# Mixer's beginning: mup turned on TensorE, z weights unscaled, modulation rows 2 to 5 at the first heads, tables in the setup

### Which function is being tuned?

```python
mod = (silu(c) @ wmod).reshape(4, 6, 1, -1)            # rows 0..5: sa, ca, ga, sb, cb, gb
ga = (2 * (ga >= 0) - 1) * maximum(abs(ga), 0.25)      # row 2; gb, row 5, likewise
h = layernorm(x) * (1 + ca) + sa                        # rows 0 and 1 are needed first
proj = h @ W_in * mup                                   # mup: one factor per column
z, xBC, dt = split(proj)
xBC = silu(causal_conv4(xBC)); x, B, C = split(xBC)
dt = softplus(dt + dt_bias); decay = exp(-dt * exp(A_log))
y = scan(x, B, C, decay, dt) + D * x                    # 64 heads of 16, state of 128
g = y * silu(z)
g = g * rsqrt(mean(g * g) + 1e-5) * norm_w
x = x + ga * (g @ W_out)
h = layernorm(x) * (1 + cb) + sb                        # rows 3 and 4
x = x + gb * experts(h)                                 # 32 experts, 4 for each token
```

### What was edited?

The vector `mup` is loaded as 18 rows of 128 and turned to columns by one TensorE transpose, instead of a load of single elements. The z weights are no longer scaled and stored: units load the plain columns of `W_in`, the factor goes into tanh's scale (one instruction for each half of a pair), into the weights of the sum of squares (`sqw`) and into `nwc`. The loads of `wmod` 2 to 5 move behind the first load of x for unit 1, their matmuls from after step -9 to after step -1, and their rows on VectorE to steps 0 to 2, into `h2`. `tables()` runs before the steps. `W_out` is loaded one step earlier, and its scaling goes from VectorE (steps 0 to 3) to ScalarE (steps -2 to 5). ScalarE issues its later loads behind its first two activations.

```diff
 # sync
-                for i in range(2):
-                    sp.dma_start(zw[i], w_in[:, :, i * HID:(i + 1) * HID]).then_inc(s_zw[i], 16)
                 weight_load(2)
-                for j in range(2, 6):
-                    sp.dma_start(wm[j], wmod[j]).then_inc(s_wm[j], 16)
...
-                    if n in (-14, -13):
-                        sp.wait_ge(s_zscaled, 2 * (n + 15))
-                        for k in range(2):
-                            sp.dma_start(zw_d[2 * (n + 14) + k], zw[n + 14][:, :, k * UT:(k + 1) * UT]).then_inc(s_zw_d, 16)
+                    if -13 <= n <= -10:
+                        if n == -10:
+                            sp.wait_ge(s_mod, 2)
+                        sp.dma_start(wm[n + 15], wmod[n + 15]).then_inc(s_wm[n + 15], 16)
                     if n == -6:
+                        sp.dma_start(wout[:, :, :], w_out).then_inc(s_wo, 16)
+                    if n == 4:
                         sp.wait_ge(s_row, 1)
...
-                    if n == -5:
+                    if n == 5:
                         sp.wait_ge(s_rows, 64)
-                        sp.dma_start(wout[:, :, :], w_out).then_inc(s_wo, 16)
                         mod_load(0)
                         residual(0)
 # tensor
+                        if u == 0:
+                            pe.wait_ge(s_cols, 1)
                         pe.wait_ge(s_sq, 2 * (u + 1))
                         for k in range(8):
-                            last = nc.tensor.matmul(t[32 * (k % 4):32 * (k % 4 + 1), 0:P], ones[:, 0:32], sq[:, k, :],
+                            last = nc.tensor.matmul(t[32 * (k % 4):32 * (k % 4 + 1), 0:P], sqw[:, k, :], sq[:, k, :],
...
+                pe.wait_ge(s_const, 5)
+                pe.wait_ge(s_mupc, 16)
+                nc.tensor.transpose(bank[1][:, 0:8 + NCH], mup18[:, :], ident[0:8 + NCH, 0:8 + NCH]).then_inc(s_mupT, 1)
                 pe.wait_ge(s_silu_c, 1)
                 mod_rows(range(2))
...
-                    if n == -9:
+                    if n == -1:
                         mod_rows(range(2, 6))
 # scalar
-                        nc.scalar.activation(half[:, :, :].rearrange("p i t -> p (i t)"), t[:, :], ACT.Tanh,
-                                             scale=0.5).then_inc(s_th, 1)
+                        for side in range(2):
+                            j = 2 * tile[2] + side
+                            ins = nc.scalar.activation(half[:, side, :], t[:, side * UT:(side + 1) * UT], ACT.Tanh,
+                                                       scale=halfz[:, j:j + 1])
+                        ins.then_inc(s_th, 1)
...
+                    if -2 <= m < 6:
+                        if m == -2:
+                            act.wait_ge(s_wo, 16)
+                            act.wait_ge(s_scaled, 3)
+                        nc.scalar.activation(wout[:, m + 2, :], wout[:, m + 2, :], ACT.Copy,
+                                             scale=nwc[:, m + 2:m + 3]).then_inc(s_wout, 1)
 # vector
+                dve.wait_ge(s_mupT, 1)
+                link(nc.vector.tensor_copy(mupc[:, :], bank[1][:, 0:8 + NCH]))
+                mupz = mupc[:, 0:8]
+                link(nc.vector.tensor_scalar(halfz[:, :], mupz, 0.5, None, ALU.mult))
+                nc.vector.scalar_tensor_tensor(out=sqw[:, :, :], in0=b3(mupz, 32), scalar=1.0, in1=b3(mupz, 32), op0=ALU.mult,
+                                               op1=ALU.mult).then_inc(s_cols, 1)
                 for q in range(2):
                     stats(0, q)
...
-                link(nc.vector.tensor_scalar(nwc[:, :], nwc[:, :], 0.5, None, ALU.mult))
+                nc.vector.tensor_tensor(nwc[:, :], nwc[:, :], halfz[:, :], ALU.mult).then_inc(s_scaled, 1)
...
+                tables()
...
-                    if n in (-14, -13):
-                        scale_z(n + 14)
-                    if n in (-8, -7):
-                        mod_row(2 * n + 18)
-                        mod_row(2 * n + 19)
-                    if n == -6:
-                        tables()
-                    if 0 <= n < 4:
-                        scale_out(2 * n)
-                        scale_out(2 * n + 1)
+                    if 0 <= n < 3:
+                        for j in ((2,), (3, 4), (5,))[n]:
+                            mod_row(j)
```

More of the change, by code:

```diff
@@ L167, in mixer @@
 def mixer(nc, x, cT, wmod, w_in, w_out, convp, vecs, mup, nw, dcol, gwT,
-          mod_d, cum_d, zw_d, x2_d, h2_d, bank, ident, upto, ones, tv, ti):
+          mod_d, cum_d, x2_d, h2_d, bank, ident, upto, ones, tv, ti):
     place, tanhs, weights = plan_banks(), plan_tanh(), plan_weights()
@@ L184, in mixer @@
         cvp = sb("cvp", [P, NCH, TAPS + 1])
-        mupc = sb("mupc", [P, NCH])
+        mup18 = sb("mup18", [8 + NCH, P])
+        mupc = sb("mupc", [P, 8 + NCH])
+        halfz = sb("halfz", [P, 8])
+        sqw = sb("sqw", [P, 8, 32])
         nwc = sb("nwc", [P, 8])
@@ L238, in mixer @@
         h2T = soft
-        mod_at = {j: (slice(32 * (j % 2 if j < 2 else j - 2), 32 * (j % 2 if j < 2 else j - 2) + BATCH), int(j > 1))
-                  for j in range(6)}
+        mod_at = {0: (slice(0, BATCH), sb_b, 0), 1: (slice(32, 32 + BATCH), sb_b, 0)}
+        mod_at.update({j: (slice(32 * (j - 2), 32 * (j - 2) + BATCH), h2, 3) for j in range(2, 6)})
         wm = [yg[:, :, :, :].rearrange("p i (k a) t -> p (i k) (a t)", a=4)]
@@ L245, in mixer @@
         wm += [x_t[1][:, :, :].rearrange("p q (a n) -> p (q a) n", n=HID)]
[L246 to L249, removed]
+        wm += [wm[0]]
         mupd = cums[:, 0:HEADS]
@@ L257, in mixer @@
         s_mupc = sem("s_mupc")
+        s_mupd = sem("s_mupd")
+        s_mupT = sem("s_mupT")
+        s_cols_in = sem("s_cols_in")
         s_cvp = sem("s_cvp")
@@ L264, in mixer @@
         s_wdt = sem("s_wdt")
[L265 to L268, removed]
         s_wo = sem("s_wo")
@@ L359, in weight_load @@
                     else:
-                        src = zw_d[tile[2]]
+                        src = w_in[:, :, tile[2] * UT:(tile[2] + 1) * UT]
                     sp.dma_start(wring[i % TRIO][:, :, :], src).then_inc(w_ld[i % TRIO], 16)
@@ L417, in _ @@
                     u, s = divmod(n, STEPS)
-                    if n in (-14, -13):
-                        sp.wait_ge(s_zscaled, 2 * (n + 15))
-                        for k in range(2):
-                            sp.dma_start(zw_d[2 * (n + 14) + k], zw[n + 14][:, :, k * UT:(k + 1) * UT]).then_inc(s_zw_d, 16)
+                    if -13 <= n <= -10:
+                        if n == -10:
+                            sp.wait_ge(s_mod, 2)
+                        sp.dma_start(wm[n + 15], wmod[n + 15]).then_inc(s_wm[n + 15], 16)
                     if n == -6:
+                        sp.dma_start(wout[:, :, :], w_out).then_inc(s_wo, 16)
+                    if n == 4:
                         sp.wait_ge(s_row, 1)
                         for j in range(2, 6):
-                            rows, i = mod_at[j]
-                            sp.dma_start(mod_d[:, j * HID:(j + 1) * HID], wout[rows, i, :]).then_inc(s_rows, 16)
-                    if n == -5:
+                            rows, tile, i = mod_at[j]
+                            sp.dma_start(mod_d[:, j * HID:(j + 1) * HID], tile[rows, :]).then_inc(s_rows, 16)
+                    if n == 5:
                         sp.wait_ge(s_rows, 64)
-                        sp.dma_start(wout[:, :, :], w_out).then_inc(s_wo, 16)
                         mod_load(0)
@@ L435, in _ @@
                     while pending < len(weights) and weights[pending - TRIO] in closes(n):
-                        if weights[pending][0] == "zpair" and pending < STEPS:
-                            sp.wait_ge(s_zw_d, 64)
                         weight_load(pending)
@@ L484, in arg @@
                         j = 2 * n + i
-                        if j == 0:
-                            pe.wait_ge(s_row2, 6)
                         if j >= 2:
@@ L497, in heads @@
                             pe.wait_ge(y_free[a // 4], c)
+                        elif a:
+                            pe.wait_ge(s_row2, 6)
                         pe.wait_ge(s_xdt, 2 * c + a // 4 + 1)
@@ L624, in _ @@
                 pe.wait_ge(s_row2, 2)
-                pe.wait_ge(s_const, 5)
                 for j in range(2):
-                    rows, i = mod_at[j]
+                    rows, tile, i = mod_at[j]
                     for k in range(KH):
-                        last = nc.tensor.transpose(bank[2 + j][:, 4 * k:4 * k + 4],
-                                                   wout[rows, i, P * k:P * (k + 1)], ident[rows, rows])
+                        last = nc.tensor.transpose(bank[2 + j][:, 4 * k:4 * k + 4], tile[rows, P * k:P * (k + 1)],
+                                                   ident[rows, rows])
                 last.then_inc(s_modT, 1)
@@ L645, in _ @@
                 act.dma_start(vrow[:, :], vecs[0:1, :].broadcast_to([P, 2 * HEADS + EXP])).then_inc(s_vec, 16)
```

(36 more changed lines are left out.)

### What does the profiler show before the change?

The page is one execution under the profiler, slowest core; times in us unless marked ns, Lnnn a source line. Parts: engine busy times, 40 slices in busy tenths (PEclk is TensorE's granted clock), DMA queues, the critical chain, the costliest instruction groups (busy, mean ns, idle before and its releaser), DMA issues. The chain is left out here.

```text
span 1377.6 us, 21044 instructions
## 1 busy us (share of the span) xinstructions
PE 1187.6 (86%) x6582; PEld 719.4 (52%) x6582; DVE 878.1 (64%) x1645; ACT 606.7 (44%) x1289; POOL 442.8 (32%) x408
## 2 busy tenths in 40 slices
PE   4679999989999989999897447999999999999950
PEld 2456566665666656666564234444444444444420
DVE  3768868698687885977866483444444444444427
ACT  1346666756668565776565122222222222222210
POOL 3021222332314224142143222444444444444420
PEclk8879999999999999999997657999999999999985
DMA  9452222332224223232210297968897998955558
GB/s 334 141 187 64 63 80 86 110 90 61 85 86 126 70 76 89 87 96 68 77 51 26 93 350 303 321 144 229 275 342 217 330 282 242 280 94 91 95 107 329
DMA packets 97249, 216.17 MB, mean 157 GB/s; under 512 B 18912, under 2 KB 43744, under 8 KB 92144
## 3 DMA queue, kind: packets, MB, share of 16 engines
q1 hardware_dynamic: 71696, 159.59, 33.9%
q0 software_dynamic: 18848, 46.02, 15.6%
q10 hardware_dynamic: 6592, 9.13, 1.9%
HBM read 168.26 MB, written 46.45 MB: 156 GB/s over the span
## 5 line engine op out<-in xcount | busy, mean ns | idle before, releaser
L1673 PE MATMUL bank<-wr,xT 128*128 x672 | 303.0, 593 | 0.2 <-issue 0.2
L528 PE MATMUL bank<-hT,wring 128*128 128x256 f32 x1152 | 285.3, 400 | 13.7 <-DVE sq L1150 5.5
L528 PEld LDWEIGHTS bank<-hT,wring 128*128 128x128 f32 x1152 | 223.2, 200 | 55.8 <-issue 14.9
L1673 PEld LDWEIGHTS bank<-wr,xT 128*128 128x128 f32 x672 | 127.8, 191 | 160.4 <-issue 160.4
L1631 POOL DMA_INDIRECT acc_d<-yo,idx x82 | 130.1, 1587 | 242.2 <-DVE yo L1762 242.2
L1740 DVE TENSOR_TENSOR gu<-bank,br 128x512 f32<-128x512 f32 x84 | 58.1, 691 | 219.5 <-PE bank L1673 219.5
L1179 DVE TENSOR_TENSOR M<-M,cbm 128x1024 f32<-128x1024 f32 x128 | 165.7, 1294 | 36.4 <-ACT M L764 35.3
L759 ACT ACTIVATE M<-bank 128x512 f32<-128x512 f32 x256 | 139.1, 600 | 105.2 <-PE bank L490 105.2
L1722 ACT ACTIVATE at<-bank 128x256 f32<-128x256 f32 x83 | 31.8, 383 | 337.9 <-PE bank L1680 337.9
L1689 PE MATMUL bank<-wr,at 128*128 x328 | 154.3, 593 | 0.0
L764 ACT ACTIVATE M<-M 128x512 f32<-128x512 f32 x256 | 148.5, 641 | 0.0
(11 more groups left out here) (238 smaller groups left out, 1629.5 us busy)
## 6 DMA issues: line engine op xcount, KB each, us to landing
wr<-in_wexp SPq DMA_DIRECT2D x32, 1536.0 KB, 9.3
wring<-in_w_in SPq DMA_DIRECT2D x40, 512.0 KB, 4.5
wring<-zw_d SPq DMA_DIRECT2D x32, 512.0 KB, 3.6
br<-in_bexp SPq DMA_DIRECT2D x32, 512.0 KB, 10.6
acc_d<-zero SPq DMA_DIRECT2D x2, 4352.0 KB, 19.0
x_in<-in_x SPq DMA_DIRECT2D x8, 512.0 KB, 5.0
x<-in_x SPq DMA_DIRECT2D x16, 256.0 KB, 4.5
x_d<-x SPq DMA_DIRECT2D x16, 256.0 KB, 4.6
```

Source lines behind the costliest of these rows:

```text
L528: last = nc.tensor.matmul(t[:, side * UT:(side + 1) * UT], w[:, k, side * P:(side + 1) * P], hT[:, k, :], start=(k == 0), stop=(k == KH - 1))
L1673: product = nc.tensor.matmul(GUB[c][:, :], xT[c][:, k * P:(k + 1) * P], part(wr, rings[u + LAG], k * 2 * FF, 2 * FF), start=(k == 0), stop ...
```

### What were the times without the change?

| | before |
|---|---|
| time, median of 3 runs | 1376.32 us (1373.14 to 1380.41) |
| the profiled execution's own time | 1379.3 us |
| its span | 1377.6 us |
| PE busy | 1187.6 us, 86% |
| DVE busy | 878.1 us, 64% |
| ACT busy | 606.7 us, 44% |
| POOL busy | 442.8 us, 32% |

### Did it help?

The edit saved 0.64% of the run time.

| | before | after |
|---|---|---|
| time, median | 1377.55 us (6 runs, 1373.14 to 1380.89) | 1369.10 us (6 runs, 1367.25 to 1371.49) |
| ratio, 95% interval | | 0.9936 [0.9912, 0.9959] |
| the profiled execution's own time, its span | 1379.3, 1377.6 us | 1370.73, 1369.0 us |
| store of the decay parts issued | 75.46 us | 56.47 us |
| first `arg` matmul | 88.11 us | 67.89 us |

The kernel is faster by 0.64%, about 8.5 us. Measured once more it took 1370.12 us, ratio 0.9940 [0.9919, 0.9962].

A forecast was written before the change was run, and what follows sets the result against it. Before the first heads the kernel was taken as a chain delayed by VectorE, not a throughput problem. The gain was 15.5 - 3.5 - 1 - 1 = 10 us, so 1366 us, range 1358 to 1373 us.

The forecast's parts named there:

- The chain ahead of the first heads: Before the decay parts: rows 8.0 us, tables 4.3 us and a wait of 3.33 us leave VectorE, together about 15.5 us.
- The earlier start of ScalarE: At the kernel's start: saves under 1 us, since the `wmod` loads soon become the limit.
- The wait of 3.33 us: Before the decay parts: VectorE's wait for the matmuls of modulation rows 2 to 5 goes away, 3.33 us.
- The rows at the first heads: Steps 0 to 2: 8 us of rows on VectorE delay the masks, `W_out` scaling leaves; 1 us net loss allowed.
- The rows' matmuls, 3.5 us on the path: On TensorE directly before the first heads: matmuls of rows 2 to 5 give back about 3.5 us.
- The split tanh: ScalarE: perhaps 0.2 us more, 32 times, mostly hidden as ScalarE is busy 60 to 70%; 1 us allowed.
- the prediction's way to the other side: Steady part: TensorE waits for the split tanh, about 0.4 us for each of 32 pairs, 13 us, giving 1379 us.

### Why was the prediction right, and where it was not?

Below, the lead is how much earlier an event comes in the changed kernel's trace than in the trace before, and heads are the matmuls of a step's 8 heads.

**The main cause.** The gain in time comes from work taken out of VectorE's queue in front of the decay parts: modulation rows 2 to 5 and the constant tables. With both put back, and all else of the change kept, the kernel took 1378.74 us, against 1377.2 before and 1369.1 as changed. With the tables alone put back it took 1374.69 us, with the rows alone put back 1371.95 us. The prediction named this cause, 1366 us against the 1369.1 measured; the gain was forecast as 10 us and was 8.5.

The traces give rows and tables a smaller part. The heads of step 4 came at 113.4 us before, 107.1 with both put back and 100.9 as changed: 6.1 of the 12.5 us are theirs, and the other half belongs to the rest of the change and to the clock. With both put back, only the two shortest of ten executions (1373.75 and 1374.40 us) beat the median before; the other eight took 1377.58 to 1382.90 us, at a lower mean granted clock (0.919 to 0.923, against 0.925 and 0.927). So putting rows and tables back cost 9.6 us in time, some 3 us more than these traces show at step 4, and the difference goes with the clock. Whether their place brings that about stays open.

**The chain ahead of the first heads: right, and larger than its sum.** The prediction took 8.0 us of rows, 4.3 us of tables and 3.3 us of waiting from VectorE, 15.5 us in all. The store of the decay parts came 19.0 us earlier (75.46 to 56.47 us) and the first `arg` matmul 20.2 us earlier. From VectorE's first convolution to the store it was 38.6 us before, 35.2 with rows and tables put back, and 22.4 as changed. So rows and tables make 12.8 us, close to the 12.3 that their instructions took before, and the rest of the change makes 3.4, close to the wait. The other 2.7 us of the store's lead are an earlier first convolution (36.83 to 34.10 us). Part of these at least is the clock's: its first half-rate stretch in the record ran from 24.1 to 34.4 us before and from 21.7 to 28.5 after, and TensorE's 16 matmuls for `dt`, in front of most of the conv columns, took 3.52 us before and 1.89 after. The earlier start of ScalarE, forecast as under 1 us, brought the first matmuls of rows 0 and 1 from 13.07 to 12.21 us, where they wait for a load of `wmod`.

**The wait of 3.33 us: the size stood, the cause was only half named.** The prediction put VectorE's wait down to the rows' matmuls. With these matmuls and the rows put back to their old place the wait was gone all the same, because TensorE began them at 43.41 us instead of 49.51. Before, TensorE had stood still for 2.1 us for weights. Their load was issued as soon as the buffer was free, at 35.20 us, but took 8.9 us to land, behind four z stores on the same queue; as changed, the load that answers to it took 4.5 us. The 16 matmuls after that gap took 5.38 us, partly at half clock, where 16 at full clock take 3.72. With z unscaled there are no such stores. That nothing else is behind the lateness isn't shown: no run put these stores back alone.

**The rows at the first heads: the mis-sized term.** The prediction set VectorE's 8 us of rows in steps 0 to 2 against the scaling of `W_out` that leaves the same steps, and allowed 1 us net. The lead fell from 18.4 us at the heads of step 0 to 12.5 us at those of step 4, and TensorE waited 4.5, 1.7 and 3.0 us for masks. With the sign and the floor of rows 2 and 5 left out, the heads of step 4 came at 95.7 instead of 100.9 us and the kernel took 1363.95 us. So this term is about 5 us. Setting 8 us against 8 us failed because of where they stand. Before, the scaling in front of the mask of step 1 took 0.88 us, beside idle time of VectorE. As changed, VectorE comes to row 2 early, waits 5.84 us for its matmuls, which run directly before the first heads, and then takes 5.4 us for it; as it works in order, the mask of step 1 comes only at 83.58 us, 5 us after the heads of step 0 began.

That row's last instruction took 2.30 us beside a GpSimd instruction, and 0.69 us without. The Trainium skill (GPSIMD Engine Reference, Specifications) says that GpSimd's SBUF interfaces are shared with VectorE, with contention for VectorE instructions that have two SBUF inputs; this instruction has two, and the trace agrees.

**The rows' matmuls, 3.5 us on the path: about right.** They ran from 74.5 to 78.0 us between the last z tile and the first heads. The lead fell by only 1.9 us there (20.2 at `arg`, 18.4 at step 0), since 16 matmuls of z tiles just before them ran in 3.72 us instead of 5.41, at the full clock.

**The split tanh: 1 us allowed, no wait found.** A pair takes 0.84 us instead of 0.60. TensorE's waits from 110 to 700 us are the same in the traces of before, of the changed kernel and of one with a single tanh. In time the single tanh was faster, 1366.33 against 1370.12 us on one chip, with overlapping intervals; the prediction's way to the other side, 13 us, was not there, and a loss of some 3 us through the clock is not excluded.

**What the prediction had not: the clock's part in the rest.** The lead of 12.5 us at step 4 was 12.3 us at step 40, 10.1 us at the last heads and 8.6 us at the end. Between steps 40 and 48 it falls by 1.7 us where the clock is at half in the changed kernel's trace and at full in that with a single tanh, which keeps 12.4 us. From two traces alone a difference of 2 or 3 us in the steady part would have been laid to the change.

**That the sum came so close is partly luck.** In the traces the chain gave 4.7 us more than its 15.5, and the rows' matmuls took 1.6 us less than forecast; the rows on VectorE took 4.9 us more, and the part behind step 4 lost 3.9 us, where 1 us was allowed for the tanh. These misses cancel to 1.5 us.

### What carries over to other kernels?

Work that an in-order engine does for later use belongs into that engine's idle time, and not only off the chain that is critical now: here rows of 8 us, moved to the first heads, took back about 5 us of what they had freed. A wait is put down to the one who came last; look one step further back, at what that one had waited for, before counting its removal as the gain of one part of a change: here VectorE waited for TensorE, TensorE for weights, and the weights for stores on the same DMA queue. Where two traces of one program differ by some microseconds, compare the spans between two fixed events, and the clock in them, before the totals.

### What did the runs show of the hardware?

The clock's first half-rate stretch differed between executions: in the trace's clock record it lasted 6.8 us (21.7 to 28.5) in the first run of the changed kernel and 10.2 us (20.2 to 30.4) in the second, of the same program, whose first convolution came 1.2 us later. The view of windows from 21 to 36 us shows it, first run, then second:

```profile
21.00:36.00 15.00, 12.50 (x58) 10.87 (x59) 8.68 (x23) 3.65 (x9) 0.83 (x1) 0.77 0.59 217
```

```profile
21.00:36.00 15.00, 12.01 (x52) 10.43 (x53) 7.98 (x21) 3.64 (x8) 0.88 (x1) 0.69 0.50 185
```

The granted clock is 0.77 and 0.69; full is 2.4 GHz and half 1.2 GHz. The Trainium skill (TensorE: Matmul & The Clock Gate, What's actually happening) calls the number of half-rate matmuls at a kernel's start variable from run to run. The stretch measured here comes later: the record has the full clock in front of it, from 14.9 us in the first run and 16.8 us in the second. So no run here shows what that sentence says; these traces show that a later stretch varies as well.
